# Products without a reader in TensorE's waits, and chain steps placed in other slots, in a transformer block with a rotation

## The edit

`without_reader(n, m)` issues n bf16 products of 128x256 from a tile that holds zeros into a bank that nobody reads; it is now called at ten places in the prologue and in every slot of turn -1. q and k of batch 1 are computed, and evicted by ScalarE, ahead of turn -1 and not in its slots 0 and 1. `slot_steps` gives two chain steps to the slots of turn 0, and one to those of turns -1 and 7 (before: two in turns -1 and 7, one in turn 0). `FIRST_STEPS` goes from 5 to 8, so the MLP holds eight chain steps more; ahead of its pair loop stand eight steps, and the projection of the last batch stands there too. GpSimd computes the inverse norms of the basis rows (`basis_norms`) behind the normalisation of that turn and no longer ahead of it.

```diff
--- before.py
+++ after.py
@@ -42,7 +42,7 @@
     N_BASIS = 6
     CHAIN = (R - 1) + N_BASIS + R
     PAIRS = B // 2
-    FIRST_STEPS = 5
+    FIRST_STEPS = 8
     PAIR_STEPS = 13
 
     ctx = ExitStack()
@@ -227,7 +227,7 @@
         B_FIRST, B_LAST = -2, B + 1
 
         def slot_steps(t):
-            return 2 if t in (-1, B - 1) else 1
+            return 2 if t == 0 else 1
 
         def steps_before(t):
             return PROLOGUE_STEPS + NS * sum(slot_steps(u) for u in range(-1, t))
@@ -353,6 +353,8 @@
                     last = project(st_bank[1][:, main], wada_a[:, at:at + 128], wada_b[:, at:at + 128], silu_a, silu_b)
                     if k == 0:
                         last = project(st_bank[1][0:CB, B * (2 + i):B * (3 + i)], wada_a[:, at + 128:at + C], wada_b[:, at + 128:at + C], silu_a, silu_b)
+                    if i == 0 and k == 0:
+                        without_reader(4, m7)
                 last.then_inc(s("adaT_filled"), 1)
 
             def modulation_rests():
@@ -542,6 +544,11 @@
                     last = project(m[:, C * lt:C * lt + C], oTa[:, rows], oTb[:, rows], wp[:, 0, :], wp[:, 1, :])
                 filled(last, "proj", t)
 
+            def without_reader(n, m):
+
+                for _ in range(n):
+                    mm(m[:, 0:256], idle[:, 0:128], idle[:, 0:256], start=True, stop=True)
+
             def turn_a(t):
                 for n in range(NS):
                     if real(t + 1):
@@ -553,12 +560,8 @@
                         scores(t, n)
                     chain(chain_step(t, n, 0))
                     if t == -1:
-                        if n == 0:
-                            pe.wait_ge(s("wstack_ready"), 4)
-                            qk("qk2", (2,), 1, 6)
+                        without_reader(4, halves[1])
                         if n == 1:
-                            qk("qk01", (0, 1), 1, 5)
-                        if n == 2:
                             values(1, 7)
                         if n == 4:
                             shift(0, 0, 5)
@@ -607,35 +610,42 @@
                         entries(ENTRIES[t, n], 5)
                     chain(chain_step(t, n, 1))
 
-            def without_reader(n):
-
-                for _ in range(n):
-                    mm(m7[:, :], idle[:, 0:128], idle[:, :], start=True, stop=True)
-
             pe.wait_ge(s("idle_ready"), 1)
-            without_reader(8)
+            without_reader(16, m7)
             pe.wait_ge(s("ident_ready"), 2)
             pe.wait_ge(s("p_loaded"), 32)
             pe.wait_ge(s("gm_ready"), 2)
             mm(m4[0:R, 0:R], pa[:, :], pa[:, :], start=True, stop=False)
             mm(m4[0:R, 0:R], pbm[:, :], pbm[:, :], start=False, stop=True).then_inc(s("gram_filled"), 1)
             modulation_columns(0)
+            without_reader(2, m7)
             transpose_h(0, 6)
+            without_reader(3, m7)
             qk("qk2", (2,), 0, 7)
             qk("qk01", (0,), 0, 5, 0)
             chain(range(0, 1))
             qk("qk01", (1,), 0, 5, 1)
+            without_reader(4, ps[1])
             conditioning(0)
             conditioning(1)
+            without_reader(4, ps[1])
             chain(range(1, 2))
             modulation_columns(1)
+            without_reader(4, ps[1])
             modulation_rests()
             chain(range(2, 3))
             values(0, 7)
+            without_reader(4, ps[1])
             chain(range(3, 4))
+            without_reader(4, ps[1])
             transpose_h(1, 6)
             chain(range(4, 5))
+            without_reader(4, ps[1])
+            pe.wait_ge(s("wstack_ready"), 4)
+            qk("qk2", (2,), 1, 6)
+            qk("qk01", (0, 1), 1, 5)
             chain(range(5, 6))
+            pe.wait_ge(s("adaT_ready"), 3)
             pe.wait_ge(s("ones_ready"), 4)
             pe.wait_ge(s("msr_ready"), 1)
             for t in range(-1, B):
@@ -707,31 +717,38 @@
             pe.wait_ge(s("wfc_ready"), 6)
             pe.wait_ge(s("max_done"), NS * B)
             up_projection(0, 0)
+            chain(mlp_step(0))
             weighted(B - 1, G - 1, 7)
-            chain(mlp_step(0))
+            chain(mlp_step(1))
             up_projection(0, 1)
             by_token(B - 1, 0, 6)
-            chain(mlp_step(1))
+            chain(mlp_step(2))
             pe.wait_ge(s("exp_done"), NS * B)
             up_projection(0, 2)
             by_token(B - 1, 1, 5)
-            chain(mlp_step(2))
+            chain(mlp_step(3))
             up_projection(0, 3)
-            chain(mlp_step(3))
+            chain(mlp_step(4))
             channels(B - 1, 6)
             up_projection(0, 4)
-            chain(mlp_step(4))
+            chain(mlp_step(5))
             transpose_h(B + 3, 5)
+            chain(mlp_step(6))
+            projection(B - 1, 6)
+            chain(mlp_step(7))
             for u in range(PAIRS - 1):
                 at = FIRST_STEPS + PAIR_STEPS * u
-                up_projection(u + 1, 0)
-                chain(mlp_step(at))
-                if u == 0:
-                    projection(B - 1, 5)
+                if u:
+                    up_projection(u + 1, 0)
+                    chain(mlp_step(at))
+                    x2_channels(2 * u - 1)
+                    chain(mlp_step(at + 1))
+                    down_projection(2 * u, 0)
                 else:
-                    x2_channels(2 * u - 1)
-                chain(mlp_step(at + 1))
-                down_projection(2 * u, 0)
+                    down_projection(2 * u, 0)
+                    chain(mlp_step(at))
+                    up_projection(u + 1, 0)
+                    chain(mlp_step(at + 1))
                 chain(mlp_step(at + 2))
                 up_projection(u + 1, 1)
                 chain(mlp_step(at + 3))
@@ -1106,19 +1123,19 @@
                     drained(nc.vector.tensor_tensor(xb, m[:, 0:n * C].rearrange("p (b c) -> p b c", b=n), xb, ALU.add), f"w{lt}", key)
 
             gated("proj", B - 2, 0, res[:, :, :])
-            chain(mlp_step(0))
+            for i in range(3):
+                chain(mlp_step(i))
             by_token(B - 1, 0)
-            chain(mlp_step(1))
+            chain(mlp_step(3))
             by_token(B - 1, 1)
-            chain(mlp_step(2))
+            chain(mlp_step(4))
             mlp_statistics(B - 2)
-            chain(mlp_step(3))
-            chain(mlp_step(4))
+            for i in range(5, FIRST_STEPS):
+                chain(mlp_step(i))
+            gated("proj", B - 1, 0, res[:, :, :])
             for u in range(PAIRS - 1):
                 at = FIRST_STEPS + PAIR_STEPS * u
                 chain(mlp_step(at))
-                if u == 0:
-                    gated("proj", B - 1, 0, res[:, :, :])
                 for i in range(1, 5):
                     chain(mlp_step(at + i))
                 gated("fc2", 2 * u, 1, res2[:, :, :])
@@ -1250,11 +1267,7 @@
                     if real(t):
                         exp(t, n)
                     if t == -1:
-                        if n == 0:
-                            evac_qk("qk2", 1, 2, 1)
                         if n == 1:
-                            evac_qk("qk01", 1, 0, 2)
-                        if n == 2:
                             evac_values(1)
                         if n == 4:
                             shift(0, 0)
@@ -1292,6 +1305,8 @@
             stack_rows(act, 0, 5, 0)
             evac_values(0)
             evac_hT(1)
+            evac_qk("qk2", 1, 2, 1)
+            evac_qk("qk01", 1, 0, 2)
             for t in range(-1, B):
                 turn_a(t)
 
@@ -1611,13 +1626,13 @@
             for t in range(-1, B):
                 if t > 0:
                     shift(t, 1)
-                if t == BASIS_TURN:
-                    basis_norms()
                 if t >= 0:
                     normalise(t + 3)
                     last_parts(t + 3)
                 if real(t - 2):
                     added("proj", t - 2, res[:, :, :], "x1_ready")
+                if t == BASIS_TURN:
+                    basis_norms()
                 if t >= 0 and real(t + 1):
                     shift(t + 1, 0)
                 if real(t - 2):
```

## The computation

```python
# x: 8 x 256 x 144, cond: 8 x 144; 16 heads of 9
ada = silu(c) @ W_ada + b_ada
shift_msa, scale_msa, gate_msa, shift_mlp, scale_mlp, gate_mlp = split(ada, 6)
h = modulate(layernorm(x), shift_msa, scale_msa)
x = x + gate_msa * attention(h, W_qkv, b_qkv, W_proj, b_proj)
h = modulate(layernorm(x), shift_mlp, scale_mlp)
x = x + gate_mlp * (gelu(h @ W_fc1 + b_fc1) @ W_fc2 + b_fc2)      # FF = 576
U, _ = qr(P)                       # P: 144 x 64
A = skew(silu(cond) @ W.T + b)     # 64 x 64 per batch
z = x @ U
out = x + (z @ expm(A) - z) @ U.T
```

## The kernel as it stood

| what | value |
|---|---|
| time, median of 3 runs | 343.67 us (342.35 to 347.9) |
| the profiled execution: time, span | 342.72 us, 340.9 us |
| TensorE busy (granted clock, mean) | 289.4 us, 85% (0.838) |
| VectorE busy | 228.4 us, 67% |
| ScalarE busy | 136.0 us, 40% |
| GpSimd busy | 122.5 us, 36% |
| the chain that ended last, by engine | TensorE 49%, VectorE 31%, issue 8%, GpSimd 5% |

### Its profile

One profiled execution on the slowest core, in us unless ns is written; L12 is line 12 of the kernel. 1 busy time (PEld: TensorE's weight loads), 2 busy tenths in 40 slices (PEclk: granted clock), 3 DMA queues, 4 the chain that ended last, 5 costly groups with the idle time before them and its releaser, 6 DMA issues.

```text
span 340.9 us, 7271 instructions
## 1 busy us (share of the span) xinstructions
PE 289.4 (85%) x2614; PEld 174.2 (51%) x2614; DVE 228.4 (67%) x716; ACT 136.0 (40%) x239; POOL 122.5 (36%) x314
## 2 busy tenths in 40 slices
PE   7996867998897799898968887798798879989795
PEld 4353533544354466465634644454545555656673
DVE  4577677787679879899774799845455634565434
ACT  5112121576565546666444445533243222241311
POOL 7625434388035235282444212402046353000000
PEclk9555555699999989999995979955599967999999
DMA  7666251534724204124141000000000000000004
GB/s 211 198 146 147 59 118 31 132 112 95 203 52 91 51 21 94 50 63 99 26 96 42 3 3 1 3 3 0 2 0 1 3 1 0 0 2 1 2 0 140
DMA packets 18437, 19.60 MB, mean 57 GB/s; under 512 B 2971, under 2 KB 14941, under 8 KB 18401
## 3 DMA queue, kind: packets, MB, share of 16 engines
q1 hardware_dynamic: 17769, 18.16, 21.1%
q10 hardware_dynamic: 632, 0.97, 1.0%
HBM read 14.06 MB, written 4.88 MB: 56 GB/s over the span
## 4 chain that ended last, share of the span: by engine, by line
PE 49%; DVE 31%; issue 8%; POOL 5%; DMA 3%; ACT 2%; SPq 1%; DVEq 0%; POOLq 0%; ACTq 0%
DVE nm L992 11%; PE m L680 7%; PE pst L294 5%; PE m L511 5%; PE m L316 4%; PE pst L404 4%; PE m L300 3%; DVE gm L796 3%; DVE gp L795 3%; PE pst L295 3%; PE pst L659 2%; PE ps L659 2%; DVE qst L831 2%; PE m L294 2%; DMA qks<-nmT 2%
## 5 line engine op out<-in xcount | busy, mean ns | idle before, releaser
L1222 ACT ACTIVATE pex<-pst 128x1024 f32<-128x1024 f32 x64 | 65.5, 1024 | 61.7 <-PE pst L492 61.0
L992 DVE TENSOR_REDUCE nm<-ps 128x4 f32<-128x1024 f32 x64 | 78.1, 1220 | 16.4 <-PE ps L472 14.1
L511 PE MATMUL m<-pex,ve 128*32 128x256 f32 x512 | 39.1, 429 | 0.0
L825 DVE TENSOR_SCALAR pm<-m 64x1 f32<-64x1 f32 x64 | 13.6, 212 | 36.7 <-PE m L316 36.4
L472 PE MATMUL ps<-qks 54*128 54x256 bf16 x256 | 28.3, 303 | 8.1 <-DVE nm L992 8.0
L300 PE MATMUL m<-gm,ident 64*64 64x65 f32 x126 | 24.4, 282 | 9.7 <-DVE gm L796 8.7
L316 PE MATMUL m<-qst,ident 64*64 64x64 f32 (+42 forms) x128 | 21.2, 247 | 12.1 <-DVE qst L831 11.7
L316 PEld LDWEIGHTS m<-qst,ident 64*64 64x64 f32 x128 | 13.7, 150 | 34.1 <-DVE qst L831 26.0
L300 PEld LDWEIGHTS m<-gm,ident 64*64 64x64 f32 x126 | 14.3, 159 | 31.3 <-DVE gm L796 22.6
L492 PE MATMUL pst<-qks 56*128 56x256 bf16 x256 | 27.4, 294 | 1.0 <-DMA qks<-nmT 1.0
L1551 POOL TENSOR_TENSOR xin<-xin,res 128x288 f32<-128x288 f32 x15 | 11.9, 793 | 42.9 <-DVE res L1021 42.9
(11 more groups left out here) (246 smaller groups left out, 549.0 us busy)
## 6 DMA issues: line engine op xcount, KB each, us to landing
qks<-scr_qk SPq DMA_DIRECT2D x62, 72.0 KB
scr_qk<-parts SPq DMA_DIRECT2D x24, 144.0 KB, 2.0
qks<-scr_qk SPq DMA_DIRECT2D x58, 36.0 KB
wrT_a<-in_w_rot_dram SPq DMA_DIRECT2D x8, 256.0 KB
gates<-scr_ada SPq DMA_DIRECT2D x2, 576.0 KB, 6.6
out_dram<-xin SPq DMA_DIRECT2D x8, 144.0 KB, 2.0
xin<-in_x_dram SPq DMA_DIRECT2D x1, 864.0 KB, 10.6
qks<-nmT SPq DMA_DIRECT2D x28, 4.0 KB
```

Source lines behind the costliest of these rows:

```text
L511: last = mm(m[32 * j:32 * j + 32, 0:L], columns[:, 32 * (4 * g + j) - 16 * second:][:, 0:32], pex[:, n % 4, 2 * e + i, :], start=(n % 4 == ...
L992: nc.vector.tensor_reduce(nm[:, lt, :, 2 * g:2 * g + 2], ps2[:, :, :].rearrange("p e (h l) -> p e h l", h=2), AX.X, ALU.max, negate=True). ...
L1222: nc.scalar.activation(pex[:, n % 4, :, :], pst[0][:, :, :], ACT.Exp, scale=ATT_SCALE).then_inc(s("exp_done"), 1)
```

## On the chip

The edit saved 4.0% of the run time.

The changed kernel took 329.54 us (median of four, 328.46 to 336.46) against 343.46 us before (median of four, 342.35 to 347.9): a ratio of 0.9595, 95% interval 0.9532 to 0.9657. It is faster by 13.9 us in the medians.

The account below looks back on a forecast made before the run. TensorE at half clock from 8.5 to past 58 us was taken as the bound, with serial-step waits before the first exponentials. Terms 11 - 5 + 4 - 2 + 4 + 8 - 4 were given as 16 to 20 us: 326 us, range 315 to 337.

Parts of the forecast that it names:

- the front: Up to turn 0: zero products, early q and k, one step per slot moved from turn -1; 11 - 5 + 4 - 2.
- Turn 7 and the MLP: Last attention turn: fewer steps and less waiting save about 8 us; eight steps more in the MLP give back 4.
- 11 forecast: Turn -1: one step per slot moved out, eight slots near 2 us, saving about 11 us.
- 2 forecast: Ahead of turn -1: early q and k of batch 1 cost about 2 us that were partly waiting.
- If they keep the clock up, the products of 8.5-25 shorten.: At 8.5-25 us: zero products fill waits; products shorten until VectorE's splits and q/k reload bound; 4 us.
- The slots of turn 0 at 2.6 us: Turn 0: the added step lengthens slots from about 1.93 to 2.6 us, giving back 5 us.
- As the clock holds: Whole kernel: the terms sum to 16 to 20 us saved, depending on how the clock holds.
- The row norms: GpSimd: norms no longer hold it 3.91 us ahead of a normalisation TensorE waited for; saves 4 us.
- The way to the other side: Clock stays at half, zero products fill a full stream, moved steps cost the gains: near 346 us; slower by over 2%: 0.04.

Follow-up runs that it names:

- the kernel with turn 7 filled: Kernel before with nothing moved, zero products added around the first chain step of every slot in turn 7: 339.52 us against 341.82 us, ratio 0.9952.

## Afterwards

### Why the prediction was right, and where its terms were wrong

The main cause: turn 7, the last attention turn, got rid of one of its two chain steps per slot. With these moves alone the kernel before fell from 345.7 to 327.44 us (ratio 0.9489), as much as the whole change gained (0.9595). Turn 7 took 15.54 or 15.55 us in all four traces with one step per slot, and 29.71 to 32.53 us in the three with two and nothing added to it. The steps went into the MLP, which grew by less: it took 94.17 to 99.67 us in the four traces with eight steps more, and 89.42 to 92.94 us in the four without.

- **The time.** 326 us was forecast, in 315 to 337 us; 329.54 us was measured. The direction and the size held (16 to 20 us forecast, though the terms add up to 16; 13.9 us measured), but in part by luck: the front was forecast to save 8 us and lost about 3 when measured alone, and the last turn's moves were to save 4 us and saved about 18. The parts measured alone do not add up to the whole either: they come to some 20 us with the row norms, and the change brought 13.9.
- **Turn 7 and the MLP: right mechanism, mis-sized.** The forecast was 8 us saved and 4 us given back. Measured alone it is about 18 us net; the two traces of the whole change and of the kernel before have 16.86 saved and 4.04 given back. The forecast took only half of what two serial steps per slot cost in this turn. A step is a product and then four small VectorE operations that each wait for the one before, and the next step came 1.35 to 1.42 us later even at the full clock. Two of them left TensorE idle for 5.86 us of the turn, and the turn ran mostly at half clock (0.58), where the same 16 products of a weighted sum took 1.94 us instead of 1.07. TensorE's timeline of turn 7 before (L316 is the step's product, L511 the weighted sum):

```profile
216.12 1.07 PE L511 MATMUL m<-pex,ve 128*32 128x256 f32 x16
217.23 0.32 PE L316 MATMUL m<-qst,ident 64*64 64x54 f32 x2
...
218.58 0.31 PE L316 MATMUL m<-qst,ident 64*64 64x53 f32 x2 [0.71 <-DVE qst L831]
...
220.00 0.44 PE L316 MATMUL m<-qst,ident 64*64 64x52 f32 x2 [0.53 <-DVE qst L831]
...
222.55 1.94 PE L511 MATMUL m<-pex,ve 128*32 128x256 f32 x16
```

With one step per slot TensorE was busy 14.96 of 15.55 us at the full clock, and no step waits here: each hides behind the other products.

```profile
222.49 0.32 PE L316 MATMUL m<-qst,ident 64*64 64x55 f32 x2
...
224.06 0.32 PE L316 MATMUL m<-qst,ident 64*64 64x54 f32 x2
...
225.58 0.32 PE L316 MATMUL m<-qst,ident 64*64 64x53 f32 x2
```

- **Which of the two, steps or clock.** With two steps per slot left in place and the clock held at 1.00 by zero products, turn 7 took 28.74 us and the kernel 339.52 against 341.82 us (ratio 0.9952, interval 0.9896 to 1.0008). Sixteen steps that start at least 1.32 us apart take some 21 us, an estimate, so 15.55 us needed the steps moved. How much of the 16.86 us the clock alone would bring stays open, between 3.67 us (32.41 less 28.74) and some 11 (32.41 less 21), because the zero products themselves took part of that turn. The new order of the first products of the MLP, which goes with the moved steps, was not measured apart from them.
- **The front: wrong.** The zero products, the early q and k and the step moved from turn -1 to turn 0 were to save 11, give back 5, save 4 and cost 2: 8 us. Put into the kernel before alone they took 348.66 against 345.7 us (ratio 1.0115); the change without them had a ratio of 0.9574, against 0.9595 with them. Two terms came out near their size in the traces: turn -1 fell by 10.79 us (11 forecast), and in the change without its zero products, which has the early q and k ahead of turn -1, the first maxima started 2.36 us later than before (31.75 against 29.39 us; 2 forecast). Three steps of the forecast failed:
  - *"If they keep the clock up, the products of 8.5-25 shorten."* They did not: from 9.66 to 36.52 us TensorE was busy all the time and had a mean clock of 0.52. In that full stream the zero products only lengthened it: the first maxima started at 36.52 us, against 29.39 us before, and at 31.75 us in the change without them. In turn -1, where TensorE waits, the clock was 1.00 with them and 0.50 without, and the turn took 18.32 against 20.01 us.
  - *The slots of turn 0 at 2.6 us.* They took 3.64 us in the mean, as those of turn -1 had with two steps before. The forecast started from 1.93 us and the full clock, which hold for its later slots; over all eight, turn 0 took 2.39 us a slot before, at a mean clock of 0.79. So what turn -1 saved (10.79 us in the trace, the early q and k among it) came back in turn 0 (9.99 us, its lower clock among it): moving a serial step from one turn to another that also has to wait for it gained nothing here.
  - *"As the clock holds."* It was 1.00 in turn -1, but 0.64 in turn 0 and 0.71 in turn 1 (before: 0.79 and 1.00), and turn 1, in which no step was moved, took 5.80 us longer. Why it fell there the runs do not show. The stages up to the end of turn 1 are together 12.13 us longer in that trace. In the kernel with the front alone they were 12.1 us longer as well (turn 2 starts at 112.27 us, against 100.17), and in the one trace without the zero products 2.14 us (102.31 us, clock 0.73 and 0.93 in turns 0 and 1). But in the kernel with the front alone turn 7 and the MLP were 2.7 and 3.5 us shorter than before, and the span only 4.5 us longer (345.4 against 340.9 us). So an execution can regain behind the front part of what it loses in it; how much, the runs do not settle.
- **The row norms: right.** Moving them behind the normalisation on GpSimd was forecast to save 4 us; alone it took the kernel from 345.7 to 340.94 us (0.9886, interval 0.9799 to 0.9973). In the trace of the changed kernel turn 5 fell by 6.36 us, both waits of the transposes gone and the clock at 1.00 (before: 0.87). On top of the last turn's moves they can't be seen in the time (0.9574 with both, 0.9489 with the last turn alone, on another chip); whether what they gain is given back further on is not settled.
- **The way to the other side.** It named the half clock and zero products in a full stream. Both happened in the front; they did not turn the result because the last turn's moves gained some 18 us and not 4.

### What to carry to other kernels

A step of a serial chain of small operations costs part of its round trip where a stage has enough other products between two steps (eight more of them in the MLP cost some 6 us, or 0.7 us each, by the mean of four traces on either side), and all of it (here 1.32 to 1.42 us) or more where it has not; place it by the work that is left in each stage, not evenly. In turn 7 two such steps in a slot cost by the wait, and the clock was lower too (0.58, against 1.00 with one step per slot); the two losses were not parted in full. Zero products that were to keep TensorE at the full clock did not raise it in a stream that was already full, and delayed all that followed. In waits the clock was at 1.00 with them, but no run here shows that they make the kernel faster.

### What the runs showed of the hardware

TensorE was busy 26.86 of 26.86 us from 9.66 to 36.52 us with the zero products in it, and its mean clock there was 0.52. The products agree: a group of four zero products took 1.03 us in that stretch and 0.61 us at the full clock (in the kernel with turn 7 filled). The Trainium skill ("TensorE: Matmul & The Clock Gate", section "What's actually happening") says that the throttled state is the default and that activity releases it; in this trace a full busy share did not.

The granted clock of a window can be wrong. In the run with the last turn's moves alone the column reads 1.00 ahead of turn 0, while four products of the maxima took as long as before at half clock:

```profile
30.61:59.69 29.08, 21.82 (x95) 11.32 (x94) 21.80 (x66) 5.03 (x12) 10.50 (x17) 1.00 0.24 64
```

```profile
34.59 0.61 PE L472 MATMUL ps<-qks 54*128 54x256 bf16 x4
```

At the full clock the same four took 0.39 us. The mean clock of that execution, 0.979, is therefore too high; the run of the change without its front shows the same (1.00 from 31.13 to 60.22 us, with 0.61 us for the four). The Trainium skill ("TensorE: Matmul & The Clock Gate", section "Seeing it yourself") says that the clock events in traces have been observed to be unreliable; these two runs agree. A product's own duration is the better witness. In turn 7 the two agree: in the traces where the column reads 1.00 for all of it, each weighted sum of 16 products took 1.07 us.
